# A four-layer graph network: 16 instead of 14 of 28 edge columns picked by TensorE, in an inner loop of two columns, and 12 instead of 14 indirect gathers

### Which function is being tuned?

```python
m = jnp.tanh(x[src] * edge_weight[:, None])                # layer 0
h0 = jax.ops.segment_sum(m, dst, num_segments=N)
# layer 1: attention with 16x16 matrices per edge (not touched by the change)
h2 = jax.ops.segment_max(x[src] * edge_weight1, dst, num_segments=N) @ W.T + b
h3 = gin(relu(gin(x)))   # gin: (1 + eps) * x + segment_sum(x[src], dst), then two dense layers
x = layernorm(x + h)     # after each layer
```

### What does the change do?

TensorE takes 16 columns of each step (336 matmuls), in a loop of eight turns of two columns each, whose operands are addressed through the loop's register; each turn signals. GpSimd gathers 12 columns; from the third on, each gather waits for a number of these signals. The indices and, in passes 0 and 1, the weights are loaded whole, once, instead of step by step; ScalarE copies each step's 12 index columns into a buffer of their own. The mask of a step is one VectorE instruction instead of four. In pass 0 the slices are counted once each instead of twice, and only in 50 of the 56 steps. The rest of the diff moves buffers to make room.

```diff
-R = 14
+R = 16
+TB = 2
+RB = R // TB
...
+SL = (NB + 1) // 2
+NS = 2 * SL
...
-        sidx = sb("sidx", [P, 2, U], I32)
-        wts = sb("wts", [P, 2, U])
+        sidx = sb("sidx", [P, K], I32)
+        cidx = sb("cidx", [P, 2, A], I32)
...
+        wts = z[:].rearrange("p a g c -> p (a g c)")[:, 0:K]
...
+        slot = [ps[:, 4 * s:4 * s + 4, :].rearrange("p b (t c) -> p (b t) c", c=P) for s in range(2)]
...
-                def load(g, s):
-                    sp.dma_start(sidx[:, s, :], src[:, bass.ds(g * U, U)]).then_inc(q["idx"][s], 16)
-                    if n < 2:
-                        sp.dma_start(wts[:, s, :], (ew, ew1)[n][:, bass.ds(g * U, U)]).then_inc(q["w"][s], 16)
-
                 def load_quot(g, s):
                     sp.dma_start(quot[:, s, :], quot_tab.rearrange("k q -> (k q)")[bass.ds((g * U + A) * P, R * P)]
                                  .partition_broadcast(P)).then_inc(q["quot"][s], 16)

-                def round_(j, more, more_quot):
+                def round_(j, more_first, more_second):
                     for s in range(2):
                         sp.wait_ge(q["run"][s], done + j + 1)
                         sp.sem_inc(s_sp, 1)
                         sp.dma_start(table[:, bass.ds((2 * j + s) * (U * D), U * D)],
                                      run[:, s].rearrange("p u c -> p (u c)")).then_inc(q["put"][s], 16)
-                        if more:
-                            load(2 * j + 2 + s, s)
-                        if more_quot or (more and s == 0):
+                        if (more_first, more_second)[s]:
                             sp.wait_ge(q["hot"][1 - s], done + j + 1 + s)
                             sp.sem_inc(s_sp, 1)
                             load_quot(2 * j + 3 + s, 1 - s)

-                for s in range(2):
-                    load(s, s)
+                if n < 2:
...
+                    sp.dma_start(wts, (ew, ew1)[n]).then_inc(s_wts, 16)
                 if n == 0:
+                    sp.dma_start(sidx[:], src).then_inc(s_sidx, 16)
...
-                def round_(j, first):
+                def round_(j, first, slice_):
                     for s in range(2):
-                        pool.wait_ge(q["idx"][s], 16 * (done + j + 1))
+                        pool.wait_ge(q["idx"][s], done + j + 1)
                         if not first:
                             pool.wait_ge(used[s], done + j)
                         pool.sem_inc(s_pool, 1)
                         for u in range(A):
-                            gather(msg[:, s, u, :], table, sidx[:, s, u:u + 1]).then_inc(q["got"][s], 16)
-                        if n == 0:
+                            blocks = u * RB // A
+                            if blocks:
+                                pool.wait_ge(q["pick"][s], (done + j) * RB + blocks)
+                                pool.sem_inc(s_pool, 1)
+                            gather(msg[:, s, u, :], table, cidx[:, s, u:u + 1]).then_inc(q["got"][s], 16)
+                        if slice_:
                             pool.wait_ge(s_pidx[s], j + 1)
                             pool.sem_inc(s_pool, 1)
                             gather(slices[:, s, :], dst, pring[:, s:s + 1]).then_inc(s_slice[s], 16)

                 if n == 0:
-                    round_(0, True)
-                with pool.Fori(1 if n == 0 else 0, HALF) as j:
-                    round_(j, False)
+                    round_(0, True, True)
+                    with pool.Fori(1, SL) as j:
+                        round_(j, False, True)
+                    with pool.Fori(SL, HALF) as j:
+                        round_(j, False, False)
...
+                else:
+                    with pool.Fori(0, HALF) as j:
+                        round_(j, False, False)
...
+            def next_indices(g, s):
+                nc.scalar.activation(cidx[:, s, :], sidx[:, bass.ds(g * U, A)], ACT.Copy).then_inc(q["idx"][s], 1)
+
+            def index_round(n, j):
                 for s in range(2):
+                    act.wait_ge(q["got"][s], (n * HALF + j + 1) * (16 * A))
+                    next_indices(2 * j + 2 + s, s)
+
+            def index_pass(n):
+                for s in range(2):
+                    next_indices(s, s)
+                with act.Fori(0, HALF - 1) as j:
+                    index_round(n, j)
+
+            def tanh_round(j, more=True):
+                for s in range(2):
+                    if more:
+                        act.wait_ge(q["got"][s], (j + 1) * (16 * A))
+                        next_indices(2 * j + 2 + s, s)
                     act.wait_ge(q["mul"][s], j + 1)
                     nc.scalar.activation(val[:, s], val[:, s], ACT.Tanh).then_inc(q["act"][s], 1)

-            with act.Fori(0, HALF) as j:
+            act.wait_ge(s_sidx, 16)
+            for s in range(2):
+                next_indices(s, s)
+            with act.Fori(0, HALF - 1) as j:
                 tanh_round(j)
+            tanh_round(HALF - 1, False)
...
+                    pe.sem_inc(s_pe, 1)
+                    with pe.Fori(0, R // TB) as b:
+                        for i in range(TB):
+                            for m in range(Q):
+                                for part in range(3):
+                                    last = nc.tensor.matmul(
+                                        slot[s][:, bass.ds(b * TB + i, 1), 0:QW].rearrange("p a (q c) -> p (a q) c", c=D),
+                                        hot[s][:, m, bass.ds((b * TB + i) * P, P)], parts[:, m * Q:(m + 1) * Q, part, :],
+                                        start=m == 0 and part == 0, stop=m == Q - 1 and part == 2)
+                        last.then_inc(q["pick"][s], 1)
...
-                    dve.wait_ge(q["pick"][s], done + j + 1)
-                    for b in range(-(-R // PB)):
-                        steps = min(PB, R - b * PB)
-                        last = tt(picked[:, b * PB:b * PB + steps],
-                                  ps[:, 4 * s + b, 0:steps * QW].rearrange("p (r q c) -> p r q c", q=Q, c=D),
-                                  amask[:, b * PB:b * PB + steps].unsqueeze(3).to_broadcast([P, steps, Q, D]), ALU.mult)
-                    last.then_inc(q["read"][s], 1)
+                    dve.wait_ge(q["pick"][s], (done + j + 1) * RB)
+                    tt(picked, slot[s][:, 0:R, 0:QW].rearrange("p r (q c) -> p r q c", c=D),
+                       amask[:].unsqueeze(3).to_broadcast([P, R, Q, D]), ALU.mult).then_inc(q["read"][s], 1)
...
-                            dve.wait_ge(q["w"][s], 16 * (done + j + 1))
-                            tt(val[:, s], msg[:, s], wts[:, s, :].unsqueeze(2).to_broadcast([P, U, D]),
+                            tt(val[:, s], msg[:, s], wts[:, bass.ds(g * U, U)].unsqueeze(2).to_broadcast([P, U, D]),
...
+                            hold(v.tensor_scalar(junk[:], slices[:, s, :], nid[:, bass.ds(g, 1)], 0.0, ALU.is_le, ALU.add,
                                                  accum_out=cle[:, bass.ds(g, 1)]))
-                            hold(v.tensor_scalar(junk[:], slices[:, s, :], node, 0.0, ALU.is_lt, ALU.add,
-                                                 accum_out=clt[:, bass.ds(g, 1)]))
-                            if more:
+                            if next_:
...
+                    dve.wait_ge(s_wts, 16 * (n + 1))
                 link(v.memset(run[:, 1, U - 1, :], 0.0))
                 one_hots(0, 0, n == 0)
                 if n == 0:
-                    round_(0, True, True)
-                with dve.Fori(1 if n == 0 else 0, HALF - 1) as j:
-                    round_(j, True, False)
+                    round_(0, True, True, True, True)
+                    with dve.Fori(1, SL - 1) as j:
+                        round_(j, True, False, True, True)
+                    round_(SL - 1, True, False, True)
+                    with dve.Fori(SL, HALF - 1) as j:
+                        round_(j, True, False)
```

More of the change, by code:

```diff
@@ L51 @@
 HG = 4
-assert NB % 2 == 1 and NB // 2 + 1 < NG // 2 and NB % DC == 0 and K % (2 * G) == 0 and NG >= NB and G * D == DW
+assert NB % 2 == 1 and SL < NG // 2 and NB % DC == 0 and K % (2 * G) == 0 and NG % 2 == 0 and G * D == DW and R % TB == 0
 CONT, BOTH, CONT_NEG, BOTH_NEG = range(4)
@@ L104, in gnn_program @@
         neg, keep = resets[:, 0, :], resets[:, 1, :]
[L105 to L109, removed]
+        nidi = sb("nidi", [P, NS + 2], I32)
+        nid = sb("nid", [P, NS + 2])
+        node_id = nid[:, 1:NS]
+        pidx = sb("pidx", [P, NS])
+        cle = sb("cle", [P, NS])
         full = sb("full", [P, NB])
-        endf = sb("endf", [P, NB])
+        endf = sb("endf", [P, NS])
         endi = sb("endi", [P, NB], I32)
@@ L117, in gnn_program @@
         fidx = sb("fidx", [P, 3], I32)
-        diag = sb("diag", [P, 3, P])
         frow = sb("frow", [P, P])
@@ L162, in gnn_program @@
         smax = sb("smax", [P, G - 1, DD])
+        spare = smax[:].rearrange("p g c -> p (g c)")
```

(87 more changed lines are left out.)

### What does the profiler show before the change?

One profiled execution on the slowest core, in us unless ns is written; L12 is line 12 of the kernel. 1 busy time (PEld: TensorE's weight loads), 2 busy tenths in 40 slices (PEclk: granted clock), 3 DMA queues, 4 the chain that ended last, 5 costly groups with the idle time before them and its releaser, 6 DMA issues.

```text
span 8964.3 us, 198172 instructions
## 1 busy us (share of the span) xinstructions
PE 6118.7 (68%) x80111; PEld 5880.0 (66%) x80111; DVE 7152.4 (80%) x13409; ACT 2044.9 (23%) x2824; POOL 7007.3 (78%) x5079
## 2 busy tenths in 40 slices
PE   5888836666666666666666660788858888488884
PEld 5888835555555555555555550788858888488884
DVE  7999959999999999999999995777747677477774
ACT  0000024444444444444444442000000000000000
POOL 5777768888888888888888885677776777677775
PEclk8999967777777777777777775899979999799997
DMA  3333313333333333333333332111111111121111
GB/s 88 84 86 86 85 51 111 116 111 111 111 116 110 111 111 116 111 111 111 116 111 111 111 116 86 46 45 48 45 28 49 44 47 44 24 51 46 46 45 23
DMA packets 794205, 721.33 MB, mean 80 GB/s; under 512 B 216528, under 2 KB 753936, under 8 KB 794096
## 3 DMA queue, kind: packets, MB, share of 16 engines
q1 hardware_dynamic: 619088, 619.16, 21.7%
q0 software_dynamic: 170064, 98.99, 6.4%
q10 hardware_dynamic: 5008, 2.59, 0.1%
HBM read 225.81 MB, written 497.71 MB: 81 GB/s over the span
## 4 chain that ended last, share of the span: by engine, by line
POOL 56%; issue 27%; DVE 11%; PE 3%; DMA 1%; ACT 1%; POOLq 0%; DVEq 0%; SPq 0%; ACTq 0%
POOL hsrc L429 29%; POOL msg L429 23%; PE ps L698 3%; POOL got L429 2%; DVE run L1000 2%; DVE msg L978 1%; DVE wide_buf L963 1%; DVE st L963 1%; DVE dbuf L809 1%; DVE junk L1009 1%; DVE junk L1007 1%; POOL wide_buf L429 1%; POOL st L429 0%; DVE val L809 0%; ACT val L598 0%
## 5 line engine op out<-in xcount | busy, mean ns | idle before, releaser
L429 POOL DMA_INDIRECT hsrc<-feat,aidx x1568 | 3602.5, 2297 | 561.5 <-issue 544.2
L429 POOL DMA_INDIRECT msg<-feat,sidx x2352 | 2271.1, 966 | 834.4 <-issue 741.3
L737 PE MATMUL ps<-idm,z 128*102 128x128 f32 x4704 | 1055.6, 346 | 1619.6 <-DVE z L809 1419.1
L698 PE MATMUL ps<-parts,wide_buf 128*128 128x112 bf16 x32928 | 1708.5, 217 | 511.3 <-DVE wide_buf L963 511.1
L698 PEld LDWEIGHTS ps<-parts,wide_buf 128*128 128x128 bf16 x32928 | 1691.2, 100 | 529.3 <-issue 435.5
L753 PE MATMUL ps<-wsb,zT 102*128 102x192 f32 (+1 forms) x9408 | 1975.4, 358 | 0.0
L698 PE MATMUL ps<-parts,st 128*128 128x112 bf16 x32928 | 1747.2, 219 | 323.4 <-DVE st L963 323.4
L698 PEld LDWEIGHTS ps<-parts,st 128*128 128x128 bf16 x32928 | 1729.8, 102 | 339.7 <-DVE st L963 339.7
L753 PEld LDWEIGHTS ps<-wsb,zT 102*128 102x128 f32 x9408 | 1864.2, 230 | 19.0
L737 PEld LDWEIGHTS ps<-idm,z 128*102 128x102 f32 x4704 | 668.9, 162 | 1798.9 <-issue 1460.6
L614 ACT ACTIVATE zT<-ps 102x384 f32<-102x384 f32 x1568 | 770.1, 491 | 1714.0 <-PE ps L737 1714.0
(11 more groups left out here) (212 smaller groups left out, 4242.8 us busy)
## 6 DMA issues: line engine op xcount, KB each, us to landing
state_tab<-st SPq DMA_DIRECT2D x448, 896.0 KB, 5.3
dbuf<-quot_tab SPq DMA_DIRECT2D x224, 448.0 KB
run_tab<-run SPq DMA_DIRECT2D x224, 224.0 KB
msg<-feat,sidx POOLq DMA_INDIRECT x2352
top_tab<-smax SPq DMA_DIRECT2D x224, 128.0 KB
hsrc<-feat,aidx POOLq DMA_INDIRECT x1568, 3.4
efs<-in_ef SPq DMA_DIRECT2D x224, 59.5 KB, 1.8
msg<-in_x,sidx POOLq DMA_INDIRECT x784
```

What stands on the lines that cost most here:

```text
L429: return pool.indirect_dma_start(dest, None, table, rows_at(idx))
L698: last = nc.tensor.matmul(ps[:, 4 * s + t // PB, (t % PB) * QW:(t % PB + 1) * QW].rearrange("p (q c) -> p q c", c=D), hot[s][:, m, t * P:( ...
L737: last = nc.tensor.transpose(ps[0:CW, G, c * P:(c + 1) * P], z[:, s, k, FROM[c] * F:FROM[c] * F + CW], idm[:])
```

### How fast was the old version?

| | before |
|---|---|
| median of 3 runs (range), us | 8969.48 (8969.0 to 8973.58) |
| profiled execution's own time, us | 8966.13 |
| its span, us | 8964.3 |
| VectorE busy, us (share) | 7152.4 (80%) |
| GpSimd busy, us (share) | 7007.3 (78%) |
| TensorE matmul busy, us (share) | 6118.7 (68%) |
| ScalarE busy, us (share) | 2044.9 (23%) |

### Faster or slower?

Slower: a run takes 3.1% more time than it did.

| | before | after |
|---|---|---|
| median, us (runs) | 8970.84 (8) | 9250.79 (8) |
| range, us | 8969.0 to 8975.54 | 9248.86 to 9254.49 |
| ratio, 95% interval | | 1.0312 [1.03, 1.0323] |
| profiled execution, us | 8966.13 | 9250.0 |
| busy: TensorE matmuls, us | 6118.7 | 6676.2 |

The account below looks back on a forecast made before the run. It put GpSimd at about 17 us and TensorE at 17.3 us, so 17.4 us per step in passes 1 to 3: -84 us. With -42 us in pass 0, about -125 us: 8845 us, shaded to 8860, range 8710 to 9250.

Parts of the forecast that it names:

- what the turns of the loop cost: TensorE, each step: eight turns, mostly hidden by its queue, bring 16.5 us of matmuls to 17.3 us.
- 16.5 us of matmuls per step: TensorE, each step: matmul time scaled from 294 to 336 matmuls, 14.47 x 336/294 = 16.5 us.
- strongest way to a slower kernel: TensorE's loop: 0.5 us exposed in each of eight turns, 20.5 us per step, 9490 us; chance of slower 0.35.
- the count that was saved there: Pass 0: one slice count goes, -1.87 us in 50 steps, and both in six; together -116 us.
- The waits of the paced gathers: GpSimd, each step: ten gathers wait 0.1 to 0.3 us each, giving 1 to 3 us back.
- the boundary between two steps: GpSimd, kernel before: a group of waits there makes gathers start 1.57 us apart instead of 1.28.
- a turn of GpSimd's loop: GpSimd, kernel before: a turn shows 1.84 us idle instead of 0.30; a third of that extra is 0.5 us.
- VectorE's growth in pass 0: VectorE, pass 0: one-hots, reduction and mask grow by 2/14, +1.3 us x 56 = +74 us.
- 42 us were forecast: Pass 0: savings on counts less growth of the other VectorE work, net -42 us, as far as GpSimd follows.

### Why was the prediction wrong?

The prediction forecast a faster kernel, 8860 us with an upper bound of 9250 us; measured were 9250.79 us, 3.1% above the kernel before.

**The main cause is the inner loop on TensorE.** With this loop alone written out, and all else of the change kept, the kernel took 8691.1 us instead of 9250.8: the loop cost 560 us. The rest of the change is worth 3.0% (ratio 0.9698 [0.968, 0.9715]). The measured +3.1% is the sum of the two, a gain of about 275 us and a loss of 560 us.

**The step that failed: what the turns of the loop cost.** The prediction took 16.5 us of matmuls per step and added 0.8 us for eight turns, saying that the engine's queue would hide most of them. The matmuls were right: without the loop a step of passes 1 to 3 took 16.51 us. The turns weren't hidden. The weight loads, which run without a gap when the loop is written out, stood idle 0.2 to 0.36 us before every turn, and 1.00 us where the outer loop turns. So a step took 19.3 us instead of 17.3, and a turn cost (19.32 - 16.51)/8 = 0.35 us instead of 0.1. The prediction did name this as its strongest way to a slower kernel, with 0.5 us per turn, 9490 us and a chance of 0.35: the right mechanism, at too high a price.

**The loop costs only where TensorE is the bound.** Put alone into the kernel before, with 14 columns, the same loop changed nothing (ratio 0.9992 [0.9983, 1.0002]), though a turn took 2.41 us there too. GpSimd's 14 gathers set the pace there, at about 17.7 us per step in pass 3, and the loop went into TensorE's slack. With 12 gathers and 16 columns the bound moves to TensorE, whose chain of waits then holds nothing but its matmuls and the gaps (92.9% and 7.2% of 60 us in pass 0), and each gap is paid in full: in pass 0 as well, where a step took 19.25 us with the loop and 17.76 us without it, so that the count that was saved there bought nothing.

**The waits of the paced gathers, put at 0.1 to 0.3 us each, cost the kernel nothing.** Without them the kernel took 9251.7 us instead of 9250.8 with the loop, and 8694.3 (one run) instead of 8691.1 us without it. TensorE was the bound in passes 1 to 3 of all four, so these times can't show a small cost on GpSimd; the trace shows none for a wait that is already met. In the kernel after, two paced gathers whose signal had come start 1.25 us apart, as two did before without any wait:

```profile
8102.33 0.94 POOL L433 DMA_INDIRECT msg<-feat,cidx  x1 [1.01 <-PE ps L737]
8103.58 0.94 POOL L433 DMA_INDIRECT msg<-feat,cidx  x1 [0.30 <-issue]
```

The prediction had taken the price from two gathers of the kernel before that start 1.57 us apart instead of 1.28, as the boundary between two steps. They are no boundary. Pass 2 has 784 gathers, 56 steps of 14; counted from its first, these two are the fourth and fifth of a step, and the fourth was itself longer, 1.26 us instead of 0.97. At the real boundaries nearby, which do carry the group of waits, the gathers start 1.25 us apart:

```profile
7008.55 0.94 POOL L429 DMA_INDIRECT msg<-feat,sidx  x1 [0.30 <-issue]
7009.80 0.95 POOL L429 DMA_INDIRECT msg<-feat,sidx  x1 [0.30 <-issue]
...
7026.45 0.94 POOL L429 DMA_INDIRECT msg<-feat,sidx  x1 [0.30 <-issue]
7027.70 0.94 POOL L429 DMA_INDIRECT msg<-feat,sidx  x1 [0.30 <-issue]
```

The same count corrects the 1.84 us of idle time that the prediction took for a turn of GpSimd's loop, and from which it priced TensorE's turns at 0.5 us. The gather at 7027.70 opens a turn, after the usual 0.30 us; the idle time of about 1.9 us stands before the second gather of a turn, and only once in 112 gathers, that is every fourth turn. What it is, no run shows.

**VectorE's growth in pass 0 was put too high.** The prediction let one-hots, mask and reduction grow by 2/14, 1.3 us per step. The reduction did (2.84 to 3.24 us). The mask, now one instruction instead of four, takes 2.02 us, as the four did together (1.99 us). A one-hot comparison went from about 0.71 to 0.75 us, seven per step. That is about 0.7 us in all. So with the loop written out pass 0 became 62 us shorter (from its first to its last pick, 988 us instead of 1050), where 42 us were forecast; with the loop it took 1081 us.

**What stays open.** Why a turn can't be hidden. With four columns per turn the kernel took 8845.7 us (one run), and on one of its two buffers the turns disappeared altogether (336 loads in 16.73 us), while on the other 0.25 to 0.28 us stayed at each. Both address their operands through registers, and the signal per two columns left no gap when the loop was written out; so the cost belongs to the turn, not to the signal or to register addressing by itself. Whether it is the branch, the registers set up beside it or the fetch of instructions was not tried. The Trainium skill (Advanced Engine Details and Errata, Control Flow Timing) gives about 108 ns for a compare-and-branch; the gaps of 0.2 to 0.36 us are longer than that in this trace, and with four columns per turn one buffer shows none.

### What carries over to other kernels?

A loop's turn on the engine that feeds everything else is a term of the sum; look for the gap in front of the first instruction of each turn, and write the inner loop out, or give a turn more work, when that engine is the bound. Moving work from one engine to another moves the bound too: price the receiving engine with its own gaps, not with its busy time alone. Before a row is taken for a loop's turn or a step's boundary, count the instructions from the start of the loop to it. A change that bundles several parts can hide a gain of 3% behind a loss of 6%; undo the parts one by one before the whole is thrown away.

### What was not expected of the hardware?

TensorE's clock was higher after the change, gaps and all. In the kernel before, the granted clock was 0.94 to 0.95 in the windows of passes 0 and 3, and in the kernel after it was 1.00, the full 2.4 GHz. It isn't the loop's doing alone: with the loop written out the clock was 1.00 too, and with the loop put alone into the kernel before it was 0.95 in pass 0 and 1.00 in pass 3. One place where it had been lost is a step of pass 2 of the kernel before (its weight loads; then window, length, PE busy, granted clock, DMA share, GB/s):

```profile
7001.26 15.74 PEld L698 LDWEIGHTS ps<-parts,st 128*128 128x128 bf16 x294 [3.85 <-DVE st L963]
...
7001.30:7005.00 3.70, 3.70 (x51) 0.64 0.05 7
7005.00:7009.00 4.00, 4.00 (x86) 1.00 0.07 7
```

TensorE had idled 3.85 us before this step; its first 3.7 us ran at a mean of 0.64, that is for the most part at the lower level of 1.2 GHz, and held 51 matmuls where the next 4 us held 86. That step's loads took 15.74 us, those of a step after a shorter idle time (1.56 us) 14.47 us. With gaps of 0.2 to 0.36 us at every turn the clock was 1.00 in the windows of all four passes of the kernel after. The higher clock may also have helped the loop alone to be free at 14 columns; no run separates the two.

A pair of weight load and matmul (128 weight columns, 112 moving ones) took 16.51 us / 336 = 49 ns without gaps. The Trainium skill (TensorE: Matmul & The Clock Gate, Back-to-back issue gap) states about 81 ns for such pairs with 128 moving columns, and says that its formula for a matmul by itself, N/2.4 + 2.5 ns, comes out too low for them. Scaled to 112 columns the 81 ns would be 71 ns, an estimate from that page, and the formula gives 49.2 ns; this trace agrees with the formula and not with the 81 ns, and the measurement decides here.
